# Shorter chunks at both ends, separate call orders for the ends, variance by ScalarE squares, and a double-buffered step size

## The edit

The chunks become 256, 256, 512 tokens in the first sequence and 512, 384, 128 in the last, ten chunks instead of eight. Each engine gets four call orders: `opening` (no chunk in `scan` yet), `entry` (chunks 0 and 1 in `scan`), `step`, and `closing` (no chunk in `gate` any more). In `opening` the first states of the chunk in `prep` are scanned in that same step. The early chunks' convolution taps go to VectorE in place of ScalarE and GpSimd. The weights and biases that feed three of the four layer norms are centred on the chip, once; those norms then need only a mean square, which ScalarE computes with an accumulated Square. `dt` gets two buffers and `u` one; `1 - a*a` and its clip become one instruction with the sign turned. The orders within `step` are also shifted in places.

```diff
-SPLITS = ((512, 512), (512, 512), (512, 512), (512, 512))
+SPLITS = ((256, 256, 512), (512, 512), (512, 512), (512, 384, 128))
+ENTRY = 2
+EARLY, MEARLY = 2, 1
...
             for i in range(LAG_AHEAD, NCHUNK + LAG_TAIL):
-                step(*(chunk(i - lag) for lag in LAGS))
+                ahead, gate, prep, scan, tail = (chunk(i - lag) for lag in LAGS)
+                part = step
+                if gate is None and i > 0:
+                    part = closing
+                elif scan is None:
+                    part = opening
+                elif scan.i < ENTRY:
+                    part = entry
+                part(ahead, gate, prep, scan, tail)
...
-        dt = sb("dt", [P, H, T])
-        u = [sb(f"u{n}", [P, H, T]) for n in range(2)]
+        dt = [sb(f"dt{n}", [P, H, T]) for n in range(2)]
+        u = sb("u", [P, H, T])
...
+            def row_squares(n, ch, rows, unused):
+                if n == LN_Y and ch.i > 0:
+                    act.wait_ge(S["stored"], 16 * ch.i)
+                for b in range(ch.nb):
+                    act.wait_ge(sum_ready[n], PAIRS[ch.i] + b // 2 + 1)
+                    nc.scalar.activation(unused[:, b, :], rows[:, b, :], ACT.Square, scale=D ** -0.5,
+                                         accum_out=row_ms[n][:, b:b + 1]).then_inc(ms_row[n], 1)
...
             def normalize(n, ch, rows):
-                act.wait_ge(shift_ready[n], ch.i + 1)
+                act.wait_ge(rstd_ready[n], ch.i + 1)
                 for b in range(ch.nb):
-                    nc.scalar.activation(rows[:, b, :], rows[:, b, :], ACT.Identity, bias=shift[n][:, b:b + 1],
-                                         scale=rstd[n][:, b:b + 1]).then_inc(norm_ready[n], 1)
+                    nc.scalar.activation(rows[:, b, :], rows[:, b, :], ACT.Copy, scale=rstd[n][:, b:b + 1]).then_inc(norm_ready[n], 1)
...
+            def centre(loaded, value, rows, n, before, done):
+                dve.wait_ge(loaded, value)
+                for k in range(n):
+                    V.bn_stats(row_st6[:, k, :], rows(k)).then_inc(S["centre_stats"], 1)
...
+                    V.bn_aggr(row_mv[:, k, :], row_st6[:, k, :]).then_inc(S["centre_mean"], 1)
...
+                    V.tensor_scalar(rows(k), rows(k), row_mv[:, k, 0:1], None, ALU.subtract).then_inc(done, 1)
...
+            def opening(ahead, gate, prep, scan, tail):
+                if gate is not None:
+                    centre_b2(gate)
+                    centre_w2_0(gate)
+                if prep is not None:
+                    centre_op(prep)
+                    centre_w2_1(prep)
...
+                if prep is not None:
+                    dt_x(prep)
+                    state_input(prep, 0)
+                    state_scan(prep, 0, 0)
...
+                    state_scan(prep, 4, 1)
+                    state_input(prep, 5)
```

More of the change, by code:

```diff
@@ L265, in step @@
                     store(tail)
-            steps(sp, step)
+            steps(step, step, step, step)
             sp.wait_ge(S["stored"], 16 * NCHUNK)
@@ L397, in step @@
                     rms_residual(gate)
-                    row_scales(LN_GATE, gate)
+                if tail is not None:
+                    add_bias(LN_Y, 1, x3, x3b, S["x3b_ready"], tail)
+                if gate is not None:
+                    gate_scales(gate)
                 if scan is not None:
@@ L402, in step, with closing @@
                     save_carry(scan, 10)
+                    sum_states(scan, 8)
+                if ahead is not None:
+                    conv_add(ahead, 1)
+                if scan is not None:
+                    save_carry(scan, 11)
+                    sum_states(scan, 9)
+                if ahead is not None:
+                    conv_add(ahead, 2)
+                if scan is not None:
+                    save_carry(scan, 12)
+                    sum_states(scan, 10)
+                    sum_states(scan, 11)
+                    sum_states(scan, 12)
+                if tail is not None:
+                    row_scales(LN_OUT, tail)
+                if scan is not None:
+                    save_carry(scan, 13)
+                    save_carry(scan, 14)
+                    sum_states(scan, 13)
+                    sum_states(scan, 14)
+                    save_carry(scan, 15)
+                if gate is not None:
+                    add_bias(LN_GATE, 0, x1, x1b, S["x1b_ready"], gate)
+                if ahead is not None:
+                    conv_add(ahead, 3)
+            def closing(ahead, gate, prep, scan, tail):
+                if scan is not None:
+                    save_carry(scan, 0)
+                if tail is not None:
+                    sum_states(tail, NS - 1)
+                if prep is not None:
+                    row_scales(LN_PREP, prep)
+                if scan is not None:
+                    save_carry(scan, 1)
+                    sum_states(scan, 1)
+                    save_carry(scan, 2)
+                if tail is not None:
+                    row_scales(LN_Y, tail)
+                if scan is not None:
+                    sum_states(scan, 2)
                 if tail is not None:
@@ L431, in step @@
                     save_carry(scan, 15)
-            steps(pool, step)
+            steps(opening, entry, step, closing)
         @block.scalar
@@ L612, in step, with entry @@
+            def entry(ahead, gate, prep, scan, tail):
                 if scan is not None:
-                    state_decay(scan, 0)
+                    if scan.i > 0:
+                        state_decay(scan, 0)
+                        state_decay(scan, 1)
                 if tail is not None:
@@ L616, in step @@
                 if scan is not None:
-                    state_decay(scan, 1)
-                    state_decay(scan, 2)
+                    if scan.i > 0:
+                        state_decay(scan, 2)
+                        state_decay(scan, 3)
+                if prep is not None:
+                    row_squares(LN_PREP, prep, x2[prep.side], x1T_rows)
                 if gate is not None:
                     gate_tanh(gate, 0, 0)
-                if scan is not None:
-                    state_decay(scan, 3)
+                if prep is not None:
+                    normalize(LN_PREP, prep, x2[prep.side])
+                if tail is not None:
+                    row_squares(LN_Y, tail, x3, x3b)
                 if gate is not None:
@@ L636, in step @@
                     gate_tanh(gate, 1, 1)
+                if tail is not None:
+                    normalize(LN_Y, tail, x3)
                 if prep is not None:
                     to_channel_major(S["x2T_mm"], pA[1], x1T, S["x2T_ready"], prep, 1)
-                if tail is not None:
-                    normalize(LN_Y, tail, x3)
                 if scan is not None:
-                    state_decay(scan, 5)
+                    if scan.i > 0:
+                        state_decay(scan, 4)
+                if gate is not None:
+                    decays(gate)
+                    root_ln(gate)
+                if scan is not None:
+                    if scan.i > 0:
+                        state_decay(scan, 5)
+                if gate is not None:
+                    root_exp(gate)
+                if prep is not None:
+                    mconv_input(prep, 0)
+                    mconv_input(prep, 1)
                 if tail is not None:
@@ L669, in step @@
                 if tail is not None:
+                    relu(1, tail, 0, prep)
+                if prep is not None:
+                    z_tanh(prep, 0)
+                if tail is not None:
+                    relu(1, tail, 1)
+                if prep is not None:
+                    z_tanh(prep, 1)
+                    mconv_tap(prep, 2)
+                if tail is not None:
                     relu(1, tail, 2)
-                if scan is not None:
-                    state_decay(scan, 8)
-                if tail is not None:
                     relu(1, tail, 3)
@@ L713, in step @@
                     relu(0, gate, 2)
+                if scan is not None:
+                    state_decay(scan, 14)
+                if gate is not None:
                     relu(0, gate, 3)
@@ new lines, in step @@
+                if ahead is not None:
+                    conv_tap(ahead, 2, prep)
+                if gate is not None:
+                    relu(0, gate, 0, tail)
+                if scan is not None:
+                    state_decay(scan, 14)
+                if gate is not None:
+                    relu(0, gate, 1)
+                    relu(0, gate, 2)
+                    relu(0, gate, 3)
+                if scan is not None:
+                    state_decay(scan, 15)
+                if tail is not None:
+                    row_squares(LN_OUT, tail, x3b, x3)
@@ L732, in step, with closing @@
+                if gate is not None:
+                    relu(0, gate, 4)
                 if ahead is not None:
```

(184 more changed lines are left out.)

1139 lines of the change are left out of this document (964 added, 175 removed).

## The program it belongs to

```python
x = layernorm(x + rmsnorm(h @ out_w.T, norm_w))        # h: gated linear recurrence over time, after a 4-tap causal conv
x = layernorm(x + relu(x @ W1 + b1) @ W2 + b2)         # 256 -> 1024 -> 256
# state space sublayer: x_in, z = split(x @ in_proj.T); xc = silu(conv4(x_in)); B, C, s = split(xc @ x_proj.T)
dt = softplus(s * dt_w + dt_b)
h_t = exp(dt_t * A) * h_(t-1) + dt_t * B_t * xc_t      # 16 states for each of the 256 channels
x = layernorm(x + ((sum over states of h_t * C_t) * silu(z)) @ out_proj.T)
x = layernorm(x + relu(x @ w1 + b1) @ w2 + b2)
```

## The kernel as it stood

| | before |
|---|---|
| median of three runs | 1020.5 us (1019.75 to 1020.57) |
| the profiled execution: its time, its span | 1020.38 us, 1018.6 us |
| VectorE (DVE) busy | 800.8 us, 79% |
| TensorE (PE) busy | 788.0 us, 77% |
| ScalarE (ACT) busy | 604.5 us, 59% |
| GpSimd (POOL) busy | 556.9 us, 55% |
| mean granted TensorE clock | 0.897 of full speed |

### Profiler output for the unedited kernel

How to read it: one execution, slowest core, us unless ns; L and a number is a source line. 1 busy time by engine, 2 the same in 40 slices (tenths; PEclk the granted TensorE clock), 3 DMA queues, 4 the chain that set the end, 5 groups by cost and what they waited for, 6 DMA issues and landing times. The chain is left out here.

```text
span 1018.6 us, 8402 instructions
## 1 busy us (share of the span) xinstructions
PE 788.0 (77%) x2536; PEld 484.5 (48%) x2536; DVE 800.8 (79%) x970; ACT 604.5 (59%) x983; POOL 556.9 (55%) x419
## 2 busy tenths in 40 slices
PE   1439639855998999899979997999799796469275
PEld 0216225523553755475537553755375545226134
DVE  0400331999899999999999999999999999999711
ACT  3432745575758685868586858685857473443131
POOL 3041162257845785589457855894576466545510
PEclk9659878977999999999999999999999898589588
DMA  9000000000000010001000100010000000000000
GB/s 319 10 21 21 0 21 11 11 0 21 1 0 1 1 62 1 0 1 63 0 2 1 62 1 0 1 42 0 1 1 21 1 1 1 21 0 1 21 1 21
DMA packets 9213, 19.41 MB, mean 19 GB/s; under 512 B 1360, under 2 KB 3920, under 8 KB 9168
## 3 DMA queue, kind: packets, MB, share of 16 engines
q1 hardware_dynamic: 9168, 18.88, 5.4%
HBM read 14.68 MB, written 4.19 MB: 19 GB/s over the span
## 5 line engine op out<-in xcount | busy, mean ns | idle before, releaser
L350 POOL TENSOR_TENSOR y<-y,hC 128x1024 f32<-128x1024 f32 x112 | 271.9, 2428 | 120.0 <-DVE hC L915 116.9
L1102 PE MATMUL pC<-w,hT 128*128 128x256 f32 x1024 | 229.6, 379 | 2.3 <-ACT hT L546 2.3
L608 ACT ACTIVATE dA<-dt,A_neg 128x512 f32<-128x512 f32 x256 | 173.1, 715 | 89.2 <-DVE hs L904 88.9
L1102 PEld LDWEIGHTS pC<-w,hT 128*128 128x128 f32 x1024 | 194.0, 190 | 34.1 <-issue 4.7
L1223 PE MATMUL pS<-stack,sel 97*128 97x512 f32 x256 | 146.1, 604 | 73.7 <-DVE hs L904 73.6
L904 DVE TENSOR_TENSOR_SCAN hs<-dA,carry,pS 128x512 f32<-128x512 f32 x128 | 163.0, 1273 | 3.9 <-issue 0.4
L904 DVE TENSOR_TENSOR_SCAN hs<-dA,pS 128x512 f32<-128x512 f32 x128 | 155.3, 1214 | 9.0 <-DVE pS L889 5.4
L889 DVE TENSOR_TENSOR pS<-u,pS 128x1024 f32<-128x1024 f32 x128 | 154.9, 1210 | 2.1 <-PE pS L1223 1.8
L915 DVE TENSOR_TENSOR hC<-hs,pS 128x1024 f32<-128x1024 f32 x128 | 153.1, 1196 | 1.5 <-PE pS L1223 1.3
L1095 PE MATMUL pA<-tg,w 128*128 128x512 f32 x256 | 123.0, 623 | 16.4 <-ACT xi L554 14.5
L546 ACT ACTIVATE hT<-pA,ffb_sb 128x512 f32<-128x512 f32 x128 | 86.3, 682 | 82.6 <-PE pA L1095 82.6
(11 more groups left out here) (104 smaller groups left out, 1006.5 us busy)
## 6 DMA issues: line engine op xcount, KB each, us to landing
xt<-xT SPq DMA_DIRECT2D x8, 515.0 KB, 4.9
xtok<-x SPq DMA_DIRECT2D x8, 512.0 KB, 4.6
out<-x3b SPq DMA_DIRECT2D x8, 512.0 KB, 2.8
w<-w1a SPq DMA_DIRECT2D x1, 1024.0 KB, 9.1
w<-w2a SPq DMA_DIRECT2D x1, 1024.0 KB, 10.8
w<-w1b SPq DMA_DIRECT2D x1, 1024.0 KB, 8.3
w<-w2b SPq DMA_DIRECT2D x1, 1024.0 KB, 9.9
gate_w<-gateT SPq DMA_DIRECT2D x1, 512.0 KB, 7.0
```

The lines of the kernel that those rows point to most:

```text
L350: nc.gpsimd.tensor_tensor(y[:, :, 0:ch.T], so_far, hC[:, n % CRING, :, 0:ch.T], ALU.add).then_inc(S["y_sum"], 1)
L608: nc.scalar.activation(dA[:, k % ARING, 0:ch.T], dt[:, h, 0:ch.T], ACT.Exp, scale=A_neg[:, h, n:n + 1]).then_inc(S["dA_ready"], 1)
L1102: mm = nc.tensor.matmul(dst[:, b * D:b * D + D], src(k, t0), w[:, k, :], start=k == 0, stop=k == nk - 1)
```

## On the chip

The edit saved 5.8% of the run time.

| | before | after |
|---|---|---|
| median (lowest to highest), 4 runs each | 1020.54 us (1019.75 to 1021.15) | 961.38 us (960.87 to 963.21) |
| ratio, 95% interval | | 0.9424 (0.9408 to 0.944) |
| span of the profiled execution | 1018.6 us | 959.4 us |
| mean granted TensorE clock | 0.897 | 0.916 |

What follows compares the result with a forecast made beforehand. The prediction took VectorE to bound the middle, with TensorE right behind it. Its terms were 1020.5 - 88 + 25 - 48 + 32 + 12 - 30 + 10, about 933 us; it said 930 us, between 900 and 963 us.

Steps and rivals of the forecast that it cites:

- The middle: Steady steps: VectorE bounds them; 48 us of its work go, TensorE takes some 12 us of the gain.
- The tax by TensorE: Middle: TensorE, already 91% busy, takes some 12 us more of the gain.
- The forecast of 36 us net: Middle: 48 us of VectorE work removed, less some 12 us taken by TensorE.
- The 48 us: Middle: VectorE loses 33.5 us of row statistics, 8.8 us of aggregates and 5.5 us of clipping.
- Two more chunks: VectorE: about 110 more operations per added chunk, near 0.15 us fixed cost each, 32 us back.
- The front: Before and around the first scans: first scan 88 us earlier, at about 90 us, with 25 us given back.
- The head start: Front: the first scan starts at about 90 us instead of 177.7, which brings it forward by 88 us.
- the give-back: Front: 25 us lost, as two 256-token scans run beside 512-token gate stages with TensorE's clock near 0.8.
- The end: Last chunks: a 128-token last tail saves about 30 of 60 us, less 10 us for two more stage boundaries.
- the 10 us for boundaries: End: two more stage boundaries cost 10 us of the tail's saving.
- The strongest rival: Boundary steps and middle: starved VectorE, slower TensorE take back all gain, near 1030 us; slower by over 0.2%: chance 0.03.

## Afterwards

### Why the forecast had the way right and the size too large

**The main cause of the measured 59 us is the work taken off VectorE: mean and variance of three norms became squares on ScalarE.** With mean and variance put back on VectorE the kernel took 999.0 us instead of 961.4, 37.6 us more, and VectorE was busy 99.8 of the 101 us of a steady step. The whole front (short first chunks, early scans, orders of their own, first convolutions on VectorE) is worth 14.0 us: with it undone the kernel took 975.4 us. The short last chunks are worth 8.8 us: with the last sequence cut 512, 512 it took 971.2 us. The three sum to 60.4 us, against 58.8 by the ratio of the whole change. What is left, the one-pass clip, the moved calls and the second dt buffer among it, comes to nothing within the noise in sum; none of these was tried by itself.

**The middle: VectorE sets it, 48 us of its work go, TensorE takes 12 back.** The mechanism was right. A steady step went from 102 to 96 us with VectorE busy 95. The tax by TensorE did not show as forecast: it is busy 91 of 96 us, at a granted clock of 1.00 instead of 0.97, and 37.6 of the 40.8 us by which VectorE's total rose in the undo run counted. The forecast of 36 us net came close to these 37.6 us, in part by luck. The 48 us held 5.5 us of clipping that no run undid, the 12 us of TensorE did not show, and not all of the 37.6 us lie in the middle: by marks at the same tokens in both traces 25.5 us do, and 9.9 us come behind the last of them.

**Two more chunks cost 32 us, 16 us each.** This term was too large. I had counted 110 VectorE instructions a chunk. With the last sequence cut 512, 512 there are 84 fewer, and VectorE's busy time falls by 10.6 us (802.2 to 791.6). The price of about 0.15 us each was taken from durations. The product of u and B takes 679 ns for 512 elements a partition and 1211 ns for 1024, so 147 ns of its duration do not depend on length, and a four-element copy takes 151 ns:

```profile
L1435 DVE TENSOR_TENSOR pS<-u,pS 128x1024 f32<-128x1024 f32 x96 | 116.3, 1211 | 4.3 <-PE pS L2037 4.0
L1435 DVE TENSOR_TENSOR pS<-u,pS 128x512 f32<-128x512 f32 x32 | 21.7, 679 | 7.1 <-PE pS L2037 7.0
```

In the Trainium skill, "VectorE: DVE Perf Modes", the section "The TRN2 errata — SBUF-src ops pay a fixed extra latency per instruction" gives an fp32 `tensor_tensor` add as (N + 151) / 0.96 ns; estimated by that formula the two would take 691 and 1224 ns, within 2% of this trace. But durations overlap where nothing is waited for. The product with C takes 1.20 us for 1024 elements and the next instruction starts 1.12 us after it; for 512 elements it takes 0.66 us and the next starts after 0.58 us. That leaves about 0.05 us between starts that does not depend on length. The rows (start and duration in us) are from the kernel before, then from the changed one:

```profile
190.90 1.20 DVE L915 TENSOR_TENSOR hC<-hs,pS 128x1024 f32<-128x1024 f32 x1
192.02 1.22 DVE L904 TENSOR_TENSOR_SCAN hs<-dA,pS 128x512 f32<-128x512 f32 x1
```

```profile
102.39 0.66 DVE L1461 TENSOR_TENSOR hC<-hs,pS 128x512 f32<-128x512 f32 x1
102.97 0.68 DVE L1450 TENSOR_TENSOR_SCAN hs<-dA,pS 128x256 f32<-128x256 f32 x1
```

A short chunk thus pays between 0.05 us an instruction, in a row without waits, and 0.15 us; the undo run shows 0.13 us on average (10.6 us over 84). VectorE's total stayed at 802 us, although 42 us of statistics and 5.5 us of clipping had left it, because more than the chunks was added: the centring takes 14.2 us and the first convolutions 7.4 us.

**The front: the first scan comes 88 us earlier, 25 us are given back.** This is the step that missed. The head start itself was met (88.4 us for a forecast of 90, against 177.7 before). With 16 us for the fixed costs of one more chunk, the forecast left 47 us of it; the run with the front undone shows 14.0 us. So 74 of the 88 us were given back, where 25 and 16 had been priced. Two 256-token scan steps took 80 and 85 us, against about 98 us for one step of 512 tokens before, and VectorE idled for 52 us in them. I priced the give-back by the slow clock beside 512-token stages; the granted clock was indeed 0.78 in the first of the two, but 0.96 in the second, which took longer and had more for TensorE to do (274 matmul instructions against 187). My reading, argued and not shown, is that such a step has a length of its own, from the first product of its gate stage to the last, through four engines, which halving the scan and the prep hardly shortens. With seven eighths of one product left out for two chunks, TensorE had 9.1 us less to do in the second short step, and that step became 5.5 us shorter, so TensorE's work sets a part of it; nothing was left out in the first short step. What sets the first step stays open. VectorE's waits in the two steps end on TensorE for 24.7 us, on ScalarE for 11.9 and on GpSimd for 5.2.

**Short chunks were credited with what the early scans do.** With a 512, 512 front, the early scans kept, and the entry order used for one step only, the kernel took 960.2 us: no slower than with 256-token chunks (961.4 us), though its scans start at 135.0 us. Without the early scans, their orders and the first convolutions on VectorE the same 512, 512 front took 975.4 us. These three together give the 15 us, and which of them does was not tried; the short chunks give nothing that can be told from the noise.

**The end: 20 us saved, before the cost of a chunk.** I forecast 30 saved, 10 lost at stage boundaries and 16 for the chunk's fixed costs, 4 us net. The undo run gives 8.8 us. The tail after the last scan was 33 us shorter, about as forecast, but the 128-token scan step took 50 us where I had written 24: VectorE is busy 33 of them and otherwise waits, most often for TensorE, longest (3.9 us) for ScalarE. No run shows the 10 us for boundaries by themselves.

**The strongest rival: the short chunks starve VectorE, TensorE loses its high clock and then sets the pace of the middle.** Its first half came about at the front, with VectorE idle for 52 us in two steps. The second did not: in a steady step TensorE is busy 95% at a granted clock of 1.00, but VectorE 99%.

By parts the forecast was 47 + 36 + 4 = 87 us (a chunk's 16 us taken off the front and off the end) and the measurement 14 + 38 + 9. The front came 33 us short; the end and the middle gave 5 and 2 us more than forecast, and so the time still fell into the stated range, 2 us from its edge.

### What to carry to other kernels

In a pipeline with several stages in flight, an early start of the bottleneck engine is worth only what is left of it at the next steady step: cut both traces at the same point of the work and compare there. Do not price a fill step by the bottleneck engine's work alone: the two short steps here took 80 and 85 us with VectorE busy 53 and 61. Price one more instruction by the distance between starts, and by its duration only where the engine waits. When a change mixes sizes with call orders, undo the sizes under an order that suits them: a wrong order at the same size cost 18 us here and hid that the sizes did nothing. Before reading a step that did not move, check that the edit took something out of that step.

### What the runs showed of the hardware

A ScalarE activation with an accumulated output shows as two instructions, and the second is not free. The columns are busy us, mean ns | idle before:

```profile
L727 ACT ACTIVATE x1T<-x 128x256 f32<-128x256 f32 x32 | 13.1, 409 | 62.0 <-DVE x L1316 62.0
L727 ACT ACTIVATION_READ_ACCUMULATOR x1T<-x 128x1 f32 x32 | 6.0, 186 | 0.0
L733 ACT ACTIVATE x<-x,rstd 128x256 f32<-128x256 f32 x64 | 27.5, 496 | 6.0 <-POOL rstd L327 6.0
L718 ACT ACTIVATE x<-x,shift,rstd 128x256 f32<-128x256 f32 x32 | 16.8, 590 | 17.5 <-POOL shift L319 17.5
```

The square of 256 elements takes 409 ns and the read of its sum another 186 ns. A part comes back: the normalization without a shift is a Copy with a scale, 496 ns instead of 590 ns for Identity with a bias per partition. The 96 squares cost ScalarE 57 us and the simpler form returns 9 us.

With seven eighths of a product left out for two chunks, TensorE's granted clock was lower where work was missing: 0.91 instead of 0.96 in the second short scan step, with TensorE busy 65.7 of 79.5 us instead of 74.8 of 85. In the trace of the changed kernel 16 of the left-out instructions take 3.62 us, so the 55 that are missing in this step would be 12.4 us by estimate, and TensorE's busy time fell by 9.1 us. The difference fits slower matmuls elsewhere in the step, which was not tried by itself.
